# A pre-norm attention and gated FFN layer on 8 cores: another order of x tiles, keys and values in the first stage, earlier query maxima and an earlier second weight set

## The edit

- The list of `stage_a` is written out, with the statistics (S) and the applications (A) as steps of their own. K(1,1), V(0), V(1) and K(1,2) stand ahead of T(8); each application stands behind the square of a key.
- The second half of the evictions of tiles 0 to 3 goes from ScalarE to VectorE, and the semaphore of the evictions is split in two, one for each half. Where the waits only change from the one to the two, the hunks are left out.
- The SyncE queue holds x tile 8 back until the second value weight tile has landed, and the second half of the rotation tables is loaded behind x tile 9 in place of x tile 7.
- The maximum of the queries' norms is taken in units 9 and 10 of each head, not 10 and 11; the first rotation part of the second half goes from unit 8 to unit 10.
- The second weight set is dequantized ahead of the first two silus, its five sums are made among the first set's, and its products wait for two to five of the sums each, not for all.

```diff
@@ -35,18 +35,86 @@
     return [nc.alloc_semaphore(n) for n in names]
 
 
-def stage_a(T, K, V, Q, N):
-    for t in range(4):
-        T(t)
-    for c in range(4):
-        for g in range(G):
-            K(c, g)
-            if c < 3:
-                T(4 * (c + 1) + g)
-            if c:
-                V(4 * (c - 1) + g)
+def stage_a(T, K, V, Q, N, S, A):
+    S(0)
+    S(1)
+    A(0)
+    A(1)
+    T(0)
+    A(2)
+    S(2)
+    S(3)
+    T(1)
+    A(3)
+    T(2)
+    T(3)
+    S(4)
+    K(0, 0)
+    A(4)
+    S(5)
+    K(0, 1)
+    T(4)
+    A(5)
+    S(6)
+    K(0, 2)
+    T(5)
+    A(6)
+    S(7)
+    K(0, 3)
+    T(6)
+    A(7)
+    T(7)
+    K(1, 0)
+    S(8)
+    K(1, 1)
+    A(8)
+    S(9)
+    V(0)
+    V(1)
+    K(1, 2)
+    T(8)
+    A(9)
+    S(10)
+    V(2)
+    K(1, 3)
+    T(9)
+    A(10)
+    S(11)
+    V(3)
+    V(4)
+    T(10)
+    A(11)
+    S(12)
+    V(5)
+    V(6)
+    T(11)
+    A(12)
+    S(13)
+    V(7)
+    K(2, 0)
+    T(12)
+    A(13)
+    S(14)
+    K(2, 1)
+    V(8)
+    T(13)
+    A(14)
+    S(15)
+    K(2, 2)
+    V(9)
+    T(14)
+    A(15)
+    K(2, 3)
+    V(10)
+    T(15)
+    K(3, 0)
+    V(11)
+    K(3, 1)
+    K(3, 2)
+    K(3, 3)
     V(12)
     Q(0)
     V(13)
@@ -196,8 +264,8 @@
     wk_in = sems(nc, *(f"wk_in{g}" for g in range(G)))
     wv_in = sems(nc, *(f"wv_in{i}" for i in range(4)))
     wq_in = sems(nc, *(f"wq_in{i}" for i in range(3)))
-    bn_step, rs_step, xln_done, t_mm, t_ev = sems(
-        nc, "bn_step", "rs_step", "xln_done", "t_mm", "t_ev")
+    bn_step, rs_step, xln_done, t_mm = sems(nc, "bn_step", "rs_step", "xln_done", "t_mm")
+    t_ev = sems(nc, "t_ev0", "t_ev1")
     k_mm, kr_step, sqk_done, n2k_mm, kmax_done, k2_step, v_mm, v_done = sems(
         nc, "k_mm", "kr_step", "sqk_done", "n2k_mm", "kmax_done", "k2_step", "v_mm", "v_done")
     q_mm, qcp_done, qr_step, sqq_done, n2q_mm, qmax_done, qpr_done, qb_step, nbq_done = sems(
@@ -243,6 +311,8 @@
         for t in range(4, NT):
             x_load(t)
             if t == 7:
+                y.wait_ge(wv_in[1], 16)
+            if t == 9:
                 y.dma_start(cosT[1].ap(), dcos[:, 1024:2048]).then_inc(tab2_in, 16)
                 y.dma_start(sinT[1].ap(), dsin[:, 1024:2048]).then_inc(tab2_in, 16)
                 y.dma_start(sgt.ap(), dsg).then_inc(sc_in, 16)
@@ -333,7 +403,7 @@
             e.wait_ge(xln_done, t + 1)
             for i in range(2):
                 if t:
-                    e.wait_ge(t_ev, 2 * t - 1 + i)
+                    e.wait_ge(t_ev[i], t)
                 for c in range(8):
                     mc = 8 * i + c
                     mm = e.transpose(bankb(i)[:, c * 128:(c + 1) * 128],
@@ -351,7 +421,8 @@
             if c == 0:
                 e.wait_ge(wk_in[g], 16)
             if g == 0:
-                e.wait_ge(t_ev, 8 * (c + 1))
+                e.wait_ge(t_ev[0], 4 * (c + 1))
+                e.wait_ge(t_ev[1], 4 * (c + 1))
             if i >= 2:
                 e.wait_ge(kr_step, 4 * (i - 2) + 3)
                 e.wait_ge(sqk_done, i - 1)
@@ -364,7 +435,8 @@
                 norms_k(i - 1)
 
         def values(t):
-            e.wait_ge(t_ev, 2 * t + 2)
+            e.wait_ge(t_ev[0], t + 1)
+            e.wait_ge(t_ev[1], t + 1)
             if t >= 2:
                 e.wait_ge(v_done, t - 1)
             c, j = t // 4, t % 4
@@ -552,7 +626,10 @@
         e.wait_ge(xs_done, 20)
         for k in (3, 7, 6):
             product(0, k)
-        for q in range(1, NSET):
+        for k, pieces in zip(PLACE, (2, 2, 3, 3, 3, 4, 5)):
+            e.wait_ge(ws_done, 5 + pieces)
+            product(1, k)
+        for q in range(2, NSET):
             e.wait_ge(ws_done, 5 * (q + 1))
             for k in PLACE:
                 product(q, k)
@@ -618,16 +695,13 @@
                          scale=r[:, 1:2]).then_inc(xln_done, 1)
 
         def evict_xt(t):
             c, j = t // 4, t % 4
-            for i in range(2):
+            for i in range(1 if t < 4 else 2):
                 s.wait_ge(t_mm, 2 * t + i + 1)
                 s.copy(bass.AP(xlT[c], 8 * i * 512 + j * 128,
                                [[MCN * 512, 128], [512, 8], [1, 128]]),
-                       bankb(i)).then_inc(t_ev, 1)
-            if t < 2:
-                apply_x(t + 2)
-            elif 3 <= t < NT - 1:
-                apply_x(t + 1)
+                       bankb(i)).then_inc(t_ev[i], 1)
 
         def square_k(c, g):
             i = 4 * c + g
@@ -657,9 +731,7 @@
             s.wait_ge(qb_step, 2 * h + 1)
             s.activation(qm[:, 6:8], qm[:, 4:6], AF.Exp, scale=0.5).then_inc(qb_step, 1)
 
-        for t in range(2):
-            apply_x(t)
-        stage_a(evict_xt, square_k, evict_v, copy_q, lambda n: None)
+        stage_a(evict_xt, square_k, evict_v, copy_q, lambda n: None, lambda t: None, apply_x)
         bound_q(0)
 
         for U in range(NU + 2):
@@ -734,6 +806,9 @@
         for q in range(NSET):
             keep(q, 2, 0, f_done, s2_done)
             keep(q, 5, 1, h_done, s5_done)
+            if q == 0:
+                dequantize(1, 0)
+                dequantize(1, 1)
             if q % 2 == 0:
                 if q == 0:
                     s.wait_ge(r_out[1], 16 * OWN // 2)
@@ -741,9 +816,6 @@
                 silu(q // 2, 0, 1)
                 s.wait_ge(c12_done, q + 1)
                 silu(q // 2, 1, 0)
-            if q == 0:
-                dequantize(1, 0)
-                dequantize(1, 1)
             if q + 2 < NSET:
                 dequantize(q + 2, 0)
@@ -802,10 +874,6 @@
             c, g = i // 4, i % 4
             v.tensor_reduce(kmx.ap()[:, g * 4 + c:g * 4 + c + 1], bank(6), AX.X,
                             ALU.max).then_inc(kmax_done, 1)
-        def read_x(t):
-            if t < 4:
-                norm_x(t + 2)
 
         def rope_k(c, g):
             i = 4 * c + g
@@ -819,8 +887,6 @@
             rope_add(KT.ap()[:, g * T + c * 512:g * T + (c + 1) * 512], kr_step, i)
             if i:
                 max_k(i - 1)
-            if c < 3 and 4 * c + g + 6 < NT:
-                norm_x(4 * c + g + 6)
 
         def after_v(t):
             if t == 12:
@@ -866,9 +932,14 @@
             for k in range(4):
                 part_q(k, n)
 
-        norm_x(0)
-        norm_x(1)
-        stage_a(read_x, rope_k, after_v, first_q, max_q)
+        def evict_second(t):
+            if t < 4:
+                v.wait_ge(t_mm, 2 * t + 2)
+                v.tensor_copy(bass.AP(xlT[0], 8 * 512 + t * 128,
+                                      [[MCN * 512, 128], [512, 8], [1, 128]]),
+                              bankb(1)).then_inc(t_ev[1], 1)
+        stage_a(evict_second, rope_k, after_v, first_q, max_q, norm_x, lambda t: None)
         bias_q(0)
 
         def mask_or_sum(U):
@@ -894,8 +965,8 @@
 
         for U in range(NU + 2):
             h, u = U // NH, U % NH
-            if h + 1 < HEADS and u in (10, 11):
-                max_q(2 * h + 2 + (u == 11))
+            if h + 1 < HEADS and u in (9, 10):
+                max_q(2 * h + 2 + (u == 10))
             if U < NU:
                 mask_or_sum(U)
             if U >= 2 and (U - 2) % NH in (3, 11):
@@ -909,7 +980,7 @@
                     part_q(2, a)
                 elif u == 6:
                     part_q(3, a)
-                elif u == 8:
+                elif u == 10:
                     part_q(0, b)
                 elif u == 11:
                     part_q(1, b)
@@ -1020,12 +1091,18 @@
             v.wait_ge(m_mm[3], q + 1)
             v.wait_ge(e_done, q + 1)
             v.tensor_tensor(cs[1].ap(), cs[1].ap(), m[3], ALU.add).then_inc(c12_done, 1)
+            if q == 0:
+                weight_piece(1, 0)
+                weight_piece(1, 1)
             v.wait_ge(c21_done, q + 1)
             free_sum(q, 2)
             v.tensor_tensor(cs[2].ap(), cs[0].ap(), t, ALU.add).then_inc(f_done, 1)
             v.wait_ge(c12_done, q + 1)
             free_sum(q, 3)
             v.tensor_tensor(cs[3].ap(), cs[1].ap(), t, ALU.add).then_inc(h_done, 1)
+            if q == 0:
+                for i in range(2, 5):
+                    weight_piece(1, i)
             if up:
                 gated(q, 0, c21_done, 1)
                 gated(q, 1, c12_done, 0)
@@ -1038,8 +1115,6 @@
             if up:
                 gated(q, 2, c11_done, 0)
                 gated(q, 3, c22_done, 1)
-            if q == 0:
-                next_set(0)
 
         v.wait_ge(sd_in, 16)
         for mc4 in range(4):
```

More of the change, by code:

```diff
@@ L415, in scores @@
                 e.wait_ge(kr_step, 64)
-                e.wait_ge(t_ev, 2 * NT)
+                e.wait_ge(t_ev[0], NT)
+                e.wait_ge(t_ev[1], NT)
             elif U == 1:
@@ L460, in tensor @@
         e.wait_ge(const_in, 48)
-        stage_a(transpose_x, keys, values, lambda n: queries(n, 0, MCN), norms_q)
+        stage_a(transpose_x, keys, values, lambda n: queries(n, 0, MCN), norms_q, lambda t: None,
+                lambda t: None)
         for U in range(NU + 2):
```

## The computation

```python
# x: (B=4, T=2048, M=2048); G=4 key groups, H=4 heads in each, D=128; HID=5632
h = _layernorm(x)
q = _rope(einsum('bim,ghmd->bghid', h, w_aq))
k = _rope(einsum('bim,gmd->bgid', h, w_ak))
v = einsum('bim,gmd->bgid', h, w_av)
s = einsum('bghid,bgjd->bghij', q * D**-0.25, k * D**-0.25)
s = s - 1e30 * (i < j)
p = softmax(s)
x = x + einsum('bghid,ghdm->bim', einsum('bghij,bgjd->bghid', p, v), w_ao)
h = _layernorm(x)
def qlinear(a, wq, scale):
    return einsum('bsd,hd->bsh', a, (wq - 128.0) * scale[:, None])
gate = silu(qlinear(h, wq_gate, s_gate))
x = x + qlinear(gate * qlinear(h, wq_up, s_up), wq_down, s_down)
```

## The kernel as it stood

| what | value |
|---|---|
| median of 3 runs | 1471.24 us (1469.56 to 1471.36) |
| the profiled execution, its own time | 1471.4 us |
| its span on the slowest core (core 2) | 1469.6 us |
| spans of the 8 cores | 1465.3 to 1469.6 us |
| mean granted TensorE clock of the cores | 0.990 to 0.993 |
| busy: TensorE, VectorE, ScalarE | 1384.6, 848.4, 633.9 us |
| TensorE busy in 0 to 20, 20 to 40, 40 to 60, 60 to 80 us | 1.87, 11.91, 14.70, 6.08 us |
| TensorE busy in 80 to 100, 100 to 120, 120 to 140 us | 19.89, 19.84, 19.90 us |
| TensorE busy in 140 to 160, 160 to 180, 180 to 200 us | 19.90, 19.89, 19.19 us |
| granted clock in 40 to 60, 60 to 80, 80 to 100, 100 to 120 us | 1.00, 0.75, 0.91, 1.00 |
| DMA in 0 to 20, 20 to 40, 40 to 60, 60 to 80, 80 to 100 us | 246, 241, 242, 230, 154 GB/s |

### One profiled run, no edit

One profiled execution on the slowest core, in us unless ns is written; L12 is line 12 of the kernel. 1 busy time (PEld: TensorE's weight loads), 2 busy tenths in 40 slices (PEclk: granted clock), 3 DMA queues, 4 the chain that ended last, 5 costly groups with the idle time before them and its releaser, 6 DMA issues.

```text
span 1469.6 us, 21177 instructions; the slowest of 8 cores (1465.3 to 1469.6 us)
## 1 busy us (share of the span) xinstructions
PE 1384.6 (94%) x6792; PEld 655.9 (45%) x6928; DVE 848.4 (58%) x1464; ACT 633.9 (43%) x762; POOL 125.6 (9%) x208
## 2 busy tenths in 40 slices
PE   2589999999999899889999999999999999999998
PEld 2245444444444444434444444444444444444443
DVE  3575456666666435667878787878787513131313
ACT  5566157777777434445454555555555100000000
POOL 0000011111111000000000000000010000000000
PEclk9989999999999999989999999999999999999999
DMA  9942033332210744454444444444444747576662
GB/s 243 250 142 42 3 58 59 58 58 52 49 31 1 169 147 139 115 86 89 89 86 87 87 87 87 86 87 87 87 87 86 163 84 165 104 159 112 143 118 70
DMA packets 40138, 145.20 MB, mean 99 GB/s; under 512 B 4960, under 2 KB 5088, under 8 KB 35808
## 3 DMA queue, kind: packets, MB, share of 16 engines
q0 software_dynamic: 24768, 90.19, 35.2%
q1 hardware_dynamic: 15264, 53.66, 11.8%
HBM read 217.23 MB, written 16.78 MB: 159 GB/s over the span
## 4 chain that ended last, share of the span: by engine, by line
PE 88%; DMA 4%; ACT 3%; DVE 2%; issue 2%; SPq 0%; DVEq 0%; ACTq 0%
PE ps L536 36%; PE ps L573 21%; PE ps L490 7%; PE ps L393 7%; PE ps L374 4%; DMA a_xst<-x_kv 4%; PE ps L444 3%; PE ps L422 3%; PE ps L359 3%; PE ps L455 2%; ACT a_PT L676 2%; DVE s_qmx L849 1%; PE ps L339 1%; PE ps L452 0%; PE ps L505 0%
## 5 line engine op out<-in xcount | busy, mean ns | idle before, releaser
L536 PE MATMUL ps<-c_x2T,d_ws 128*128 128x512 bf16 x1380 | 319.6, 382 | 8.3 <-DVE d_ws L929 4.8
L573 PE MATMUL ps<-e_wd,d_gu 128*128 128x512 bf16 x1380 | 302.6, 379 | 1.5
L536 PE MATMUL ps<-d_xs,d_ws 128*128 128x512 bf16 x1034 | 241.2, 380 | 1.1
L536 PEld LDWEIGHTS ps<-c_x2T,d_ws 128*128 128x128 bf16 x1408 | 138.4, 98 | 175.3 <-issue 11.5
L696 ACT ACTIVATE d_ws<-d_ws,s_zpv 128x2048 bf16<-128x2048 bf16 x88 | 171.0, 1991 | 104.9 <-DMA d_ws<-w_gu 104.9
L573 PEld LDWEIGHTS ps<-e_wd,d_gu 128*128 128x128 bf16 x1408 | 137.7, 98 | 166.1
L676 ACT ACTIVATE a_PT<-ps,s_nbq 128x1024 bf16<-128x1024 f32 x192 | 168.8, 899 | 62.2 <-PE ps L422 57.8
L536 PEld LDWEIGHTS ps<-d_xs,d_ws 128*128 128x128 bf16 x1056 | 103.5, 98 | 125.4 <-issue 1.4
L929 DVE TENSOR_TENSOR d_ws<-d_ws 128x1024 bf16<-128x1024 bf16 x220 | 138.0, 686 | 17.0 <-ACT d_ws L696 17.0
L973 DVE TENSOR_SCALAR e_wd<-e_wd 128x2048 bf16<-128x2048 bf16 x44 | 30.3, 694 | 196.8 <-DMA e_wd<-w_d 192.2
L393 PE MATMUL ps<-a_xlT,a_wq 128*128 128x512 bf16 x496 | 129.4, 379 | 1.3 <-DVE s_qmx L849 0.5
(11 more groups left out here) (84 smaller groups left out, 1297.5 us busy)
## 6 DMA issues: line engine op xcount, KB each, us to landing
d_ws<-w_gu POOLq DMA_DIRECT2D x88, 512.0 KB, 8.0
e_wd<-w_d POOLq DMA_DIRECT2D x44, 512.0 KB, 5.6
a_xst<-x_kv SPq DMA_DIRECT2D x16, 1024.0 KB, 17.8
a_wq<-w_q POOLq DMA_DIRECT2D x16, 512.0 KB, 6.5
a_wo<-w_o POOLq DMA_DIRECT2D x16, 512.0 KB, 8.8
c_xo<-x_kv SPq DMA_DIRECT2D x8, 1024.0 KB, 8.0
r_buf<-c_rt SPq DMA_DIRECT2D x8, 1024.0 KB, 5.3
e_rsl<-r_buf SPq DMA_DIRECT2D x32, 256.0 KB, 7.3
```

Source lines behind the costliest of these rows:

```text
L536: mm = e.matmul(bank(m_bank(q, k)), wset[q % 3].ap()[:, w0 + c * 128:w0 + (c + 1) * 128], moving[k](c), start=(c == 0), stop=(c == 7))
L573: return e.matmul(bank(DBANK[t]), guT[hc].ap()[:, t * 128:(t + 1) * 128], wd[i % 5].ap()[:, hh * 512:(hh + 1) * 512], start=(hc == 0), sto ...
```

## Measured

Run time went down by 1.5%.

The changed kernel takes 1449.94 us (median) beside 1471.30 us for the kernel before in the same comparison, 21.4 us less; the ratio is 0.9854 with a 95% interval of 0.9835 to 0.9874. It lies in the stated range, and 4 us above the 1446 us that were forecast. The median counts one slow execution of 1630.89 us, in which the cores of one die had a granted clock of 0.87; here and in all experiments the differences are therefore taken between the means of the other, fast executions (here 1449.50 and 1470.91 us). The profiled execution took 1448.62 us, its slowest core spans 1447.1 us.

The account below looks back on a forecast made before the run. The x tiles were taken to set the first stage's end, with TensorE waiting on VectorE; gains of 13 (first stage), 8.5 (attention) and 4 us (second weight set) sum to 25.5, from 1471.2 to about 1446 us, range 1438 to 1457.

Parts of the forecast that it names:

- Attention, forecast 8.5 us: In attention, TensorE's 9.9 us in 13 waits for the first query maximum shrink by about 8.5 us, the maximum coming earlier.
- the maximum now comes ahead of a mask: In attention, the maximum comes a unit earlier, ahead of a mask not needed yet, giving about 8.5 us.
- The second weight set, forecast 4 us: The second weight set held TensorE 4.8 us; making its pieces before the first set's end gives 4 us.
- The first stage, forecast 13 us: In the first stage, 11.8 + 2.5 + 3 - 4 = 13 us are gained.
- the gap of 11.8 us ahead of tile 8: First stage: TensorE's 11.78 us standstill before 77.94 us is filled by four products, 14.5 us in all.
- 2.5 us of clock: First stage: V(0) took 5.49 us for 3.62 at the lower clock; without the gap some 2.5 us come back.
- 3 us for an earlier opening: First stage: moving half of the first evictions to VectorE and the applications behind the squares gives 3 us.
- 4 us for value weights that come late: First stage: V(0) wants the last value weight near 68 us, before at about 77 us; 4 us lost to waiting.

## Review

### Why the time fell, and why the first stage gave a third of what was forecast

The main cause of the 21.4 us is attention: half of it, 10.4 us, comes with the two moves in attention alone (the earlier query maxima and the later rotation part). Each of the three parts of the change was measured by itself on top of the kernel before: 10.4 us for attention, 7.2 us for the second weight set and 3.6 us for the first stage. They add to 21.2 us beside 21.4 for the whole. The forecast had 8.5, 4 and 13 us, 25.5 in all. That the total came within 4 us is luck: two terms were too small, by 1.9 and 3.2 us, and one was more than three times too large, by 9.4 us.

**Attention, forecast 8.5 us: the right wait, but only one of its two causes named, and the size too small.** TensorE waited 0.76 us for the maximum of the first half's query norms in each of 15 heads, 11.5 us in the whole kernel. The forecast read the waits from 230 us on, which left out the first two (9.9 us in 13), and took a rest off for waits that never came. After the change 0.2 us of waits remain, and the stretch from the first scores to the first projection fell from 305.0 to 293.3 us. The forecast gave as the reason that the maximum now comes ahead of a mask. That is not enough: both moves of the change are needed. With the maxima moved alone the kernel gave 3.2 us, with the rotation part moved alone 2.5 us, with both 10.4 us. VectorE's queue in that place is a sum that waits 1.8 us for TensorE, a rotation part, a mask that waits for the exponential, and the maximum. The maximum started 1.15 us behind the sum before, 0.95 us with the mask out of its way, 0.94 us with the rotation out of its way (the mask then waits 0.30 us for ScalarE), and 0.34 us with both away. The wait followed: 0.76, 0.56, 0.55 and 0.

**The second weight set, forecast 4 us: too small.** Its wait of 4.8 us went wholly. With it went the lower clock behind it: the first 15 matmuls of the second set took from 639.43 us to 645.09 us (5.7 us with a short gap among them, at a granted clock of 0.63) where 16 at full clock take 3.62 us, so about 2 us more. With this part alone the kernel gave 7.2 us. The forecast had counted the lower clock for the first stage and forgot it here.

**The first stage, forecast 13 us: this is the step that failed.** The stage gave 3.6 us by itself, and in the traces of the slowest cores the first scores moved from 191.3 to 186.6 us. The forecast was the gap of 11.8 us ahead of tile 8, 2.5 us of clock, 3 us for an earlier opening, less 4 us for value weights that come late.
- The gap and its clock were sized well. Without them 14.7 us are saved: 11.78 us of gap, and 0.2, 0.85 and 1.87 us by which one norm, T(8) and V(0) had run long behind it.
- The value weights cost nothing. The last landed by 64.9 us, and V(0) started at 74.97 us. Before, with tiles 8 and 9 and the second tables loading in the same stretch (tile 8 issued at 24.41 us), the longest of the four loads took 25.9 us to land; now, with tile 8 issued at 56.5 us, it took 15.6. That holding tile 8 back did this was not tested by itself.
- The opening lost where it should have won. K(0,0) started at 31.48 us and not at 33.86, but K(1,0) started at 64.84 us and not at 62.76: 2.1 us later. K(1,0) needs T(7), the opening ends with it, and from there on TensorE's work is the same. Splitting the first evictions gave nothing that can be seen here either: with the evictions split and the old order of steps K(1,0) started at 61.6 us in the middle of eight cores, with the old first stage at 61.1 us in the middle of 40.
- The rest, about 8 us, is waits and clock that the forecast had at nothing. K(1,0) ran in part at the lower clock (5.20 us for 3.62, so 1.6 us), and TensorE waited 0.92, 1.97, 0.93 and 1.13 us, three of these in the last 45 us, where K(3,0) follows T(15) directly and the last keys come faster than VectorE rotates them. That is 6.5 us; the other 1.4 us are small gaps that are not named one by one. The 1.6 us of clock can't be put down to the new gap of 5.13 us: with the old opening, where that gap is absent, K(1,0) took 4.96 to 6.09 us in all eight cores, and in the kernel before it took 5.01 to 6.50 us in four of them. What decides it is open.
- Together: 14.7 - 2.1 - 7.9 = 4.7 us.

**Why K(1,0) comes late.** The new order runs K(0,0) and K(0,1) back to back ahead of T(4), and so every key product of the first block one step earlier; nothing is left for TensorE between T(6) and T(7). The obvious explanation, that VectorE makes the statistics of tile 7 too late, does not go far enough. With VectorE's rotations of the first four key products cut, these statistics started at 49.92 us in place of 54.81, and T(7) at 60.26 in place of 61.46. Two rings (chains of steps that have to run once around for each tile) are nearly as long as each other: VectorE needs 6.56 us for each tile (statistics, rotation, maximum), and the ring of application, transposition and eviction through ScalarE takes 6.0 us (read from the trace; it was not shortened in a run). With the order of the opening put back as it was, and all the rest of the change kept, K(1,0) started 2.2 us and the first scores 2.2 us earlier in the middle of the eight cores (183.3 us beside 185.6), and the kernel took 1447.3 us. So the order of the opening costs about 2 us by itself. The time of that run lies inside the interval of the changed kernel's, so its gain is shown by the marks of eight cores and not by its time. What lies behind the late waits was read from the trace and not tested.

**What the slowest core adds.** The metric is the slowest of eight cores, and the stage before had a spread that the forecast didn't look at. In five profiles with the old first stage (40 cores) the first scores come between 182.8 and 192.6 us, in the middle 187.6. In two with the new one (16 cores) they come between 185.0 and 187.1 us, in the middle 185.8. The middle core thus gains 1.8 us, and the slowest of each profile 4.5 us (191.4 to 186.9 on average); the time, which goes by the slowest core, shows 3.6 us. Before, TensorE's total wait for the key maxima, which stood behind the load of tile 8, was 7.5 to 15.9 us from core to core; now it is 6.1 to 6.5 us, because other work fills the time until that tile is there. The spread is not a second reason for the miss, since the sum above closes on the slowest cores by itself. It says that the gap of core 2, which the forecast was made from, is not the gap of every core.

The Trainium skill, page "TensorE: Matmul & The Clock Gate", section "Architectural detail: the array is 16× 32×32, not 1× 128×128", says that the queues of ScalarE and VectorE are strictly first in, first out. The traces agree: in all four versions of the attention part the maximum started behind everything that stood ahead of it in VectorE's list, 0.34 to 1.15 us after the sum.

### What to carry to other kernels

When an engine waits for a small operation of another, write down all that stands between this operation and the last wait of its queue, with what each of them waits for; moving one of two obstacles may give a third of the gain or less (here 3.2 and 2.5 us for one, 10.4 for both). When a stall is filled with work moved forward, ask what the moved work had covered where it stood, and follow the ring of each engine around a tile, since the next ring may be 0.5 us shorter only. And on a program over several cores read the stall in all cores, since the slowest one, which sets the time, isn't the typical one (here the slowest gained 4.5 us and the middle one 1.8).

### What the runs showed of the hardware that was not expected

- Eight cores with the same program saw their loads land at different times. In the kernel before, the statistics of tile 8, which start on its landing, began between 67.2 and 71.2 us.
- Behind the larger gaps that are shown here TensorE's clock was at the lower of its two levels, 1.2 GHz, for a time. T(7) took 1.86 us for 1.05 behind 5.13 us of gap, at a granted clock of 0.50; V(0) took 5.49 us for 3.62 a little behind 11.78 us, with 0.65 as the mean of its stretch. Behind the waits of 0.76 us in attention no matmul was longer (384 score matmuls with a longest of 380 ns).
- The gap just ahead doesn't settle the clock by itself. In the kernel before K(1,0) stood behind the same gap of 1.93 us in six cores, and took 3.61 us in two of them and 5.01 to 6.50 us in the other four; behind 2.14 us, in core 2, it took 3.40 us (15 matmuls). With the old opening it took 5.85 us behind gaps of 1.74 and 2.31 us.
- In the profiled execution of the changed kernel all eight cores had a mean granted clock of 0.992 to 0.994 of 2.4 GHz, with TensorE busy for 96% of the span of the slowest.
